# Audio block: attention scores from per-head query-key products, 120 tokens per softmax tile, a new order of work, output projection in fp32

**Trace summary.** The page is one execution under the profiler, slowest core; times in us unless marked ns, Lnnn a source line. Parts: engine busy times, 40 slices in busy tenths (PEclk is TensorE's granted clock), DMA queues, the critical chain, the costliest instruction groups (busy, mean ns, idle before and its releaser), DMA issues.

```text
span 168.9 us, 3370 instructions
## 1 busy us (share of the span) xinstructions
PE 147.6 (87%) x1319; PEld 112.9 (67%) x1319; DVE 121.6 (72%) x244; ACT 87.3 (52%) x195; POOL 61.3 (36%) x78
## 2 busy tenths in 40 slices
PE   1999999999999889987776989298999497999993
PEld 1659999988788767776654867286565375544472
DVE  0159866356889998999999999953879999821121
ACT  3102343744089678768975993374896555500000
POOL 6700000000004434467353899930557566400000
PEclk9999999999999999999999999759999999999999
DMA  5999778285000007000000000000000000011111
GB/s 186 233 386 414 294 267 349 58 359 210 5 4 0 4 2 252 0 4 4 0 2 2 0 4 0 0 0 0 0 4 2 0 0 0 4 62 62 62 62 62
DMA packets 3471, 14.18 MB, mean 84 GB/s; under 512 B 512, under 2 KB 768, under 8 KB 3072
## 3 DMA queue, kind: packets, MB, share of 16 engines
q1 hardware_dynamic: 3456, 13.98, 22.7%
HBM read 12.67 MB, written 1.31 MB: 83 GB/s over the span
## 4 chain that ended last, share of the span: by engine, by line
PE 46%; DVE 44%; ACT 4%; issue 3%; DMA 2%; POOL 1%; DVEq 0%; POOLq 0%; ACTq 0%
PE bank L873 29%; PE o_ps L873 14%; DVE gl L844 5%; DVE e L694 4%; DVE mx L691 4%; DVE qproj L686 4%; DVE ssum L699 3%; DVE otl L742 3%; DVE qfc L686 2%; DVE ms L707 2%; DVE bnst L758 2%; DVE wo_l L733 2%; DMA wpos<-w_pos 2%; DVE lshift L770 2%; DVE lx L763 2%
## 5 line engine op out<-in xcount | busy, mean ns | idle before, releaser
L364 POOL TENSOR_TENSOR e<-e,ratio 128x256 f32<-128x256 f32 x11 | 6.7, 613 | 59.1 <-DVE ratio L701 59.0
L873 PE MATMUL bank<-zth,qfc 128*128 128x256 f16 (+2 forms) x84 | 22.3, 294 | 4.2 <-DVE ztl L751 2.1
L399 POOL TENSOR_TENSOR squ<-rel 128x384 f32<-128x384 f32 (+1 forms) x20 | 17.8, 892 | 18.0 <-ACT rel L582 11.2
L873 PE MATMUL bank<-ztl,qfc 128*128 128x256 f16 (+2 forms) x84 | 22.3, 293 | 0.0
L873 PE MATMUL o_ps<-qproj,gh 128*128 128x512 f16 (+1 forms) x60 | 19.6, 343 | 0.0
L873 PE MATMUL o_ps<-qproj,gl 128*128 128x512 f16 (+1 forms) x60 | 19.5, 344 | 0.0
L873 PE MATMUL bank<-wc,wqkv_s 128*128 128x129 f32 x160 | 19.3, 274 | 0.0
L873 PEld LDWEIGHTS bank<-wc,wqkv_s 128*128 128x128 f32 x160 | 18.7, 191 | 0.6 <-issue 0.5
L844 DVE TENSOR_TENSOR gl<-squ,gh 128x384 f16<-128x384 f32 (+1 forms) x20 | 16.6, 832 | 2.5 <-ACT gh L526 2.5
L866 DVE SCALAR_TENSOR_TENSOR orow<-o_ps,sout,h 128x512 f32<-128x512 f32 (+1 forms) x6 | 4.0, 661 | 14.6 <-PE o_ps L873 14.6
L873 PEld LDWEIGHTS bank<-zth,qfc 128*128 128x128 f16 x84 | 8.3, 99 | 9.0 <-ACT rel L582 3.7
(11 more groups left out here) (151 smaller groups left out, 354.1 us busy)
## 6 DMA issues: line engine op xcount, KB each, us to landing
wqkv_s<-wqkv SPq DMA_DIRECT2D x10, 512.0 KB, 10.2
fc_raw<-w_fc SPq DMA_DIRECT2D x1, 2560.0 KB, 9.6
proj_raw<-w_proj SPq DMA_DIRECT2D x1, 2560.0 KB, 11.1
wo_s<-wo SPq DMA_DIRECT2D x1, 1024.0 KB, 4.8
out<-orow SPq DMA_DIRECT2D x4, 256.0 KB, 2.0
pt<-xT SPq DMA_DIRECT2D x1, 320.0 KB, 3.2
wpos<-w_pos SPq DMA_DIRECT2D x1, 258.0 KB, 2.7
wcol<-w_col SPq DMA_DIRECT2D x1, 256.0 KB, 3.5
```

The source lines that it names most:

```text
L364: link(pool.tensor_tensor(eg[:, NHP:, :], eg[:, NHP:, :], ratio[:, g % 3, :].unsqueeze(2).to_broadcast([P, NHP, GP]), ALU.mult))
L399: pool.tensor_tensor(squ[k % 2][:, 0:n_tok], r_, r_, ALU.mult).then_inc(squ_rdy, 1)
L873: return pe.matmul(o, l, r, start=start, stop=stop, skip_group_check=True)
```

**Starting point.**

| what | before |
|---|---|
| time, median of 3 (lowest to highest) | 171.62 us (169.61 to 171.88) |
| span of the profiled execution | 168.9 us |
| time of the profiled execution itself | not listed apart from the three |
| PE / weight loads busy | 147.6 / 112.9 us |
| DVE / ACT / POOL busy | 121.6 / 87.3 / 61.3 us |
| chain that ended last | PE 46%, DVE 44%, ACT 4%, issue 3% |
| mean granted TensorE clock | 0.980 |

**Task.**

```python
h = patches @ W.T + b                                  # 640 x 512
x = layernorm(h)
q, k, v = x @ wq.T, x @ wk.T, x @ wv.T                 # 1024, 1024, 512 wide
attn = softmax(q_c @ k_c.T / 8 + causal)               # 16 score sets c, 64 channels each
attn = attn[:8] - attn[8:] * lam
o = attn @ v; o = o * rsqrt(mean(o*o over 8) + 1e-6) * (1 - L_INIT)
h = h + o @ wo.T
y = layernorm(h)
t = relu(y @ ternary(w_fc).T) ** 2                     # 1280 wide
out = h + t @ ternary(w_proj).T
```

**Change tried.** The queries' folded weights of one score set are multiplied with the keys' folded weights (`a_heads`, 64 deep), which gives a 128 x 128 matrix for each set. It is split, applied to the raw patches (`project`, 32 uses of three matmuls, as many as before) and the result meets the patches scaled by the keys' normalization factor (`scores`, 128 deep, fp32). A tile holds 4 blocks of 30 keys (3 series), with 16 sets of 30 queries beside each other; VectorE transposes it in blocks of 32 x 32. Mask and bias terms come in by one more matmul, whose operand is gathered by 32 small transfers. A tile is now 120 tokens, so there are six. The value bias comes in by a matmul and ScalarE evicts the values. Root factors are ln and exp with one Newton step on GpSimd. The output projection takes fp32 operands. The FFN halves are 2 and 3 token tiles, and the order of work on every engine is written out. The fillers between attention groups are gone; six stand at the start.

```diff
-BATCHES = ((0, 3), (3, 6))
-FFN_TILES = ((0, 3), (3, TT))
+FFN_TILES = ((0, 2), (2, 5))
...
-            def transpose_piece(f):
-                for c in range(2):
-                    last = pe.transpose(m_acc[f % 4][:, c * P:(c + 1) * P], mt[:, 2 * f + c, 0:P], ident[:, :])
+            def a_heads(f, *free):
+                for i in range(2):
+                    j = 2 * f + i
+                    for r in range(2):
+                        w = slice(DH * r, DH * r + DH)
+                        mm(bank[A_BANK[f][r]][:, FWS * i:FWS * i + FW], mt[w, j, 0:P], mt[w, NH + j, :], True, True)
...
+            def project(i, c, *free):
+                mm(o, ah[:, c, 0:P], ph[:, d, 0:SUB], True, False)
+                mm(o, ah[:, c, 0:P], pl[:, d, 0:SUB], False, False)
+                mm(o, al[:, c, 0:P], ph[:, d, 0:SUB], False, True).then_inc(y_mm, 1)
...
-                mm(s_acc[g % 2], ident_b[:, :], mask[:, :, :].rearrange("p c k -> p (c k)"), True, False)
-                for c in range(NPAIR):
-                    for r0 in (0, GP):
-                        last = mm(s_acc[g % 2][r0:r0 + GTOK, c * GP:c * GP + GTOK], qt[r0:r0 + GP, c, t],
-                                  kt[r0:r0 + GP, c, t], False, c == NPAIR - 1)
+                mm(o, rg[:, T, :, :].rearrange("p s q -> p (s q)"), mw[:, :, :].rearrange("p c q -> p (c q)"), True, False)
+                out3 = o.rearrange("p (c q) -> p c q", q=Q)
+                for s, m in subs(T):
+                    t0 = T * TTOK + s * SUB
+                    last = mm(out3[Q * s:Q * s + m, :, 0:m], xr[:, t0:t0 + m],
+                              yh[:, :, (c0 + s) * SUB:(c0 + s) * SUB + m], False, s == len(subs(T)) - 1)
...
+            for c in range(NC):
+                sp.dma_start(mw[0:2 * NSUB, c, 0:SUB].bitcast(F32), wh[c:c + 1, :, :].bitcast(F32)).then_inc(ld_w, 16)
+            sp.wait_ge(wl_rdy, 2)
+            for c in range(NC):
+                sp.dma_start(mw[2 * NSUB:3 * NSUB, c, 0:SUB].bitcast(F32), wl[c:c + 1, :].bitcast(F32)).then_inc(ld_w, 16)
...
-                        dve.tensor_tensor(v[:, half, :], ring[u % 3], cv_b[:, :], ALU.add).then_inc(kv_ev, 1)
+                act.activation(v[:, T, :], bank[V_BANK[T]], ACT.Copy, scale=rq[:, T:T + 1]).then_inc(v_ev, 1)
...
+            def e_rows(T):
+                dve.transpose(e[T % 3][:, :, :].rearrange("p c k -> p (c k)"), bank[S_BANK[T]]).then_inc(st_rdy, 1)
+            def transpose_a(T):
+                dve.transpose(aT[T % 2][:, :, :].rearrange("p j k -> p (j k)"),
+                              a[T % 2][:, :, :].rearrange("p j k -> p (j k)")).then_inc(at_rdy, 1)
...
-                        last = dve.tensor_tensor(
-                            otl[:, 2 * j:2 * j + 2, w],
-                            ot_acc[T % 2][:, (2 * i + j) * P:(2 * i + j + 1) * P].rearrange(
-                                "p (h q) -> p h q", q=GP)[:, :, 0:GTOK],
-                            ot[:, 2 * j:2 * j + 2, w].bitcast(F32), ALU.subtract)
+                    last = dve.tensor_copy(ot[:, :, t0:t0 + TTOK].rearrange("p j (s q) -> p j s q", q=SUB),
+                                           o_[:, :, :, 0:SUB])
...
-                    mm(wo_acc[i % 2], ot[:, k, t], wo_h[k][:, :], k == 0, False)
-                    mm(wo_acc[i % 2], ot[:, k, t], wo_l[:, k, :], False, False)
-                    last = mm(wo_acc[i % 2], otl[:, k, t], wo_h[k][:, :], False, k == KD - 1)
+                    last = mm(bank[WO_BANK[i]], ot[:, k, t], wo_s[:, k, :], k == 0, k == KD - 1)
...
-            def keep_busy(n):
-                for _ in range(n):
-                    mm(wo_acc[0][:, 0:P], ones[:, :], mean_w[:, :], True, True)
...
+            def z_factors(i):
+                pool.wait_ge(lexp2_rdy, i + 1)
+                x0, x1 = lt[:, i:i + 1], lg[:, i:i + 1]
+                link(pool.tensor_tensor(x1, x0, x0, ALU.mult))
+                link(pool.tensor_tensor(x1, x1, lx[:, i:i + 1], ALU.mult))
+                link(pool.tensor_scalar(x1, x1, -0.5, 1.5, ALU.mult, ALU.add))
+                link(pool.tensor_tensor(linv[:, i:i + 1], x1, x0, ALU.mult))
+                link(pool.tensor_tensor(x1, stat2[:, i, 0:1], linv[:, i:i + 1], ALU.mult))
+                pool.tensor_scalar(lshift[:, i:i + 1], x1, -1.0, None, ALU.mult).then_inc(shift_rdy, 1)
...
+            ternary_fc(0)
+            residual(2)
+            o_transposed(4)
+            ternary_fc(1)
+            z_lo(0)
+            ternary_fc(2)
...
+            project_out(3, (on_rdy, 5))
+            transpose_z(1, (h1_rdy, 2))
+            transpose_o(5, (ot_act, 2))
+            project_out(4, (thr_rdy, 1))
+            ffn_up(0, (on_rdy, 6))
+            ffn_up(1, (h1_rdy, 3))
...
+            ffn_up(19, (rel_rdy, 12))
+            ffn_down(0, (rel_rdy, 13))
```

More of the change, by code:

```diff
@@ L47 @@
 TT = TOK // P
[L48 to L54, removed]
+SUB = 3 * NPATCH
+Q = 32
+NS = P // Q
+NT = -(-TOK // (NS * SUB))
+TTOK = NS * SUB
+NSUB = -(-TOK // SUB)
 QKV = 5 * D
@@ L189, in audio_block @@
[L189 to L193, removed]
+        re = region(8736)
+        pt = at("pt", [P, TOK], F32, re)
+        wcol = at("wcol", [P, D], F32, re + 2560)
@@ new lines, in audio_block @@
+        rs = region(4096)
+        rt = at("rt", [P, TOK], F32R, rs)
+        osq = [at(f"osq{i}", [P, D], F32, rs + 2048 * i) for i in range(2)]
+        ro = region(6144)
+        wh = at("wh", [NC, 2, NSUB * SUB], F32R, ro)
+        vdiag = at("vdiag", [P, KD, P], F32, ro)
+        on = [at(f"on{i}", [P, D], F32, ro + 2048 * i) for i in range(3)]
+        qfc = at("qfc", [P, KD, HID], F16, region(2 * KD * HID))
+        rqp = region(2 * HC * D)
+        qproj = at("qproj", [P, HC, D], F16, rqp)
@@ L399, in _ @@
                 pool.tensor_tensor(squ[k % 2][:, 0:n_tok], r_, r_, ALU.mult).then_inc(squ_rdy, 1)
+            for i in range(0, 4):
+                bias_q(i)
+            bias_bb()
+            u_cols()
+            scale_x()
+            r_select()
+            r_rows()
+            v_diag()
+            combine(0)
+            combine(1)
+            rms_arg(0)
+            combine(2)
+            rms_factors(0)
+            normalize(0)
+            rms_arg(1)
+            combine(3)
+            rms_factors(1)
+            normalize(1)
+            rms_arg(2)
+            rms_factors(2)
+            normalize(2)
+            combine(4)
+            rms_arg(3)
+            combine(5)
+            rms_factors(3)
+            normalize(3)
+            rms_arg(4)
+            z_factors(0)
+            rms_factors(4)
+            normalize(4)
+            above_fc(3)
+            rms_arg(5)
+            z_factors(1)
+            rms_factors(5)
+            normalize(5)
+            ternary_fc(3)
+            for i in range(2, 5):
+                z_factors(i)
+            for i in range(0, 20):
+                square(i)
         @block.scalar
@@ L477, in output, with squares @@
+            def squares(T):
+                m = rows(T)
                 act.wait_ge(av_mm, T + 1)
@@ new lines, in _ @@
+            patches_hi()
+            for i in range(0, 3):
+                mt_copy(i)
+            a_hi(0)
+            for i in range(3, 8):
+                mt_copy(i)
+            evacuate(0, 0)
+            a_hi(1)
+            r_root()
+            evacuate(0, 1)
+            evacuate(0, 2)
+            a_hi(2)
+            a_hi(3)
+            evacuate(0, 4)
+            sign_fc(0)
+            r_copy()
+            w_hi()
+            evacuate(0, 12)
+            abs_fc(0)
+            evacuate(0, 13)
@@ new lines, in _ @@
+            evacuate(0, 14)
+            sign_fc(1)
+            mt_copy(8)
+            abs_fc(1)
+            mt_copy(9)
+            evacuate(1, 0)
+            evacuate(1, 1)
+            evacuate(1, 2)
+            sign_fc(2)
+            v_hi()
+            cv_hi()
+            exps(0)
+            exps(1)
+            evacuate(1, 4)
+            evacuate(1, 6)
+            evacuate(1, 7)
+            evacuate(1, 8)
+            evacuate(1, 10)
+            evacuate(1, 11)
+            evacuate(1, 12)
@@ new lines, in _ @@
+            evacuate(1, 3)
+            v_evac(0)
+            evacuate(1, 5)
+            v_evac(1)
+            exps(2)
+            evacuate(1, 13)
+            squares(0)
+            output(0)
+            v_evac(2)
+            abs_fc(2)
+            rms_root(0)
+            squares(1)
+            output(1)
+            exps(3)
+            v_evac(3)
+            v_evac(4)
+            rms_root(1)
+            squares(2)
+            output(2)
+            v_evac(5)
+            o_transposed(0)
@@ new lines, in _ @@
+            sign_fc(3)
+            exps(4)
+            rms_root(2)
+            squares(3)
+            output(3)
+            exps(5)
+            abs_fc(3)
+            sign_proj(0)
+            abs_proj(0)
+            rms_root(3)
+            sign_proj(1)
+            squares(4)
+            output(4)
+            abs_proj(1)
```

(390 more changed lines are left out.)

1307 lines of the change are left out of this document (591 added, 716 removed).

**Forecast.** The prediction took VectorE to set the pace from the first scores on, with a latency-bound third stretch; 171.6 - 16 (VectorE's path) - 4 (earlier scores) + 2 (fp32 matmuls) gave about 153 us, range 145 to 163.

**Effect.** Run time went up by 2.9%.

| | before | after |
|---|---|---|
| time, median (lowest to highest) | 170.64 us (169.61 to 171.88) | 175.50 us (174.98 to 177.05) |
| span of the profiled execution (its own time, after: 174.98) | 168.9 us | 173.3 us |
| PE / DVE busy | 147.6 / 121.6 us | 142.0 / 94.3 us |
| ACT / POOL busy | 87.3 / 61.3 us | 87.2 / 72.0 us |
| mean granted TensorE clock | 0.980 | 0.931 |

The change made the kernel slower: the ratio of after to before is 1.0293, 95% interval 1.0234 to 1.0351. The 170.64 us of before is the median of four runs; the 171.62 us above was that of the first three. VectorE has 27.3 us less work all the same.

What follows compares the result with a forecast made beforehand.

Steps and rivals of the forecast that it cites:

- The step that failed: Ahead of the scores: products of the weights are no longer transposed before use, so the first scores come 4 us sooner.
- the work that VectorE sheds: From the first scores on: softmax passes, value additions, output splitting, evictions and root factors leave VectorE, 16 us off the path.
- the price of the fp32 matmuls: Output projection: 20 fp32 matmuls take 17.8 us where 60 split ones would take 13; 2 us counted as exposed.
- The rival that was named: Scores and after: serial score matmuls (18 us), no fillers, low clock, GpSimd chains; 174 us; within 2% 0.06, slower 0.06.
- GpSimd's chains: Part of the no-gain case: long GpSimd chains, with the low clock, put the end at 174 us; no size of their own.

**Why the prediction was wrong.**

The forecast was 153 us, faster; the kernel took 175.50 us in place of 170.64.

**Main cause.** The terms that the new score matmul needs are gathered by 32 small transfers, which SyncE issues one by one at 0.78 us each, from 37.87 to 62.83 us. Until the last has landed, TensorE waits 19.6 us, and the other engines stand with it but for 0.62 us of ScalarE. With the same terms brought by three transfers through a scratch tensor the kernel took 155.72 us, 0.917 of the time before; with the gather left out it took 154.89 us; with only 16 of the 32 transfers 166.45 us; with all 32 issued half by SyncE and half by ScalarE, and nothing large beside them, 168.75 us. So about 20 us of the 175.50 are these issues: it is the number of transfers that counts, since the same 120-byte runs landed 2.90 us after the start of a single issue. The Trainium skill says it in "DMA: Bandwidth & Descriptors", section "Rules for kernel authors": many small transfers are to be coalesced into a large one. This case's trace agrees, with 26.2 us from the first issue to the first score for 32 transfers and 7.3 us for three.

**The step that failed.** The prediction said that the products of the weights are no longer transposed before use, "so the first scores should come 4 us sooner". It counted what left the path there and not what came onto it: the gather stood in the sum at nothing, without a reason. The first score matmul started at 44.2 us before and at 64.1 us after. The trace before held half of the price. Two of SyncE's issues there, and the matmul that opens each group's scores, with its first and last start:

```profile
1.15 0.42 SPq L292 DMA_DIRECT2D pt<-xT  x1
2.57 0.43 SPq L295 DMA_DIRECT2D b_b<-b  x1
```

```profile
L873 PE MATMUL bank<-mask,ident_b x11: 379/389/391, 44.2 to 74.7; 128*128 128x512 bf16 x11
```

Single issues there take mostly 0.33 to 0.43 us; at 0.43 us, 32 of them make 13.8 us. With the start of 37.9 us and the landing of 1.9 us that the trace of after shows, that alone would by this estimate have put the first scores at about 53.5 us, some 9 us later than before. The rest, 0.78 in place of 0.43 us, no row of before could show.

**The term was also mis-sized without the gather.** With the terms left out the first scores start at 45.1 us, and with three transfers at 45.9 us: 0.9 and 1.7 us later than before, not 4 us sooner. (The end of the folding ahead of it moved by 0.8 to 2.6 us between runs, so the 0.9 us is no finding, but 4 us sooner is not there.) TensorE's rows up to the first scores go the same way: 3.8 us of transposes are gone there, but the products of the weights take 2.9 us and the matmuls of the bias terms 3.8 us.

**What was right in part: the work that VectorE sheds.** The prediction took 16 us off VectorE's path and gave 2 back for the fp32 output projection, 14 us net behind the first scores. With three transfers, the way from the first score work to the end of the span took 154.0 - 45.9 = 108.1 us, before 168.9 - 44.2 = 124.7 us: 16.6 us less. So the gain is there, and the price of the fp32 matmuls held too: four of 512 columns took 3.67 us at the full clock, where the prediction's rate gives 3.56. That the size came near is partly chance. Behind the first scores VectorE shed 23.4 us (97.1 to 73.6 us busy), not 16, and the way became only 16.6 us shorter, because other engines hold it there: TensorE, which was busy 30.43 of 33.00 us in the first attention stretch already before, has 72% of the chain in the run with three transfers, GpSimd 12% and VectorE 7%. That kernel's 155.72 us is 2.7 us from the predicted 153, and this too is chance: the first scores came 1.7 us later in place of 4 us sooner, 5.7 us the wrong way, and the rest gained 2.6 us more than the 14.

**The rival that was named was wrong too.** The strongest way to no gain was put at 174 us: score matmuls one behind the other, and a low clock without the filler matmuls. The number is near, the reason is not. In the run with three transfers, at the full clock, the first tile's four score matmuls of 480 columns, two records each, stand in the timeline of TensorE as

```profile
45.94 0.47 PE L1161 MATMUL bank<-mw,rg 128*128 128x512 f32 x1 [0.61 <-DMA mw<-scr]
46.33 1.01 PE L1161 MATMUL bank<-yq,xr 128*30 128x480 f32 x8
47.27 0.41 PE L1161 MATMUL bank<-ph,ah 128*128 128x300 f32 x1
```

about 1 us for four, where one behind the other they would take 0.83 us each by the rate of the folding pieces (1.79 us for 8 of 129 columns). The clock did fall, but as a consequence of the wait: it is granted at 0.50 from 49 us until 68.7 us, while TensorE stands idle and for 4.6 us after. The first 27 matmul records behind the wait took 6.19 us, and 4.09 us in the run with three transfers, where the clock had not fallen; so the low clock adds 2.1 us to the 19.6 us. Without the wait the missing fillers cost the clock nothing in sum: worked out from the mean granted clocks, some 6.8 us stand at the lower level with three transfers (0.978 over 154.0 us), and as many before (0.980 over 168.9 us).

**GpSimd's chains.** That rival also named the long GpSimd chains, and there it had a point that the main wait hides. With three transfers the chain that ended last runs on GpSimd alone, but for short gaps, from 78.7 to 99.2 us, through normalization factors and a threshold pass of 4.79 us between them; before, GpSimd held 1% of the chain. Of the 5.4 us before 100.5 us TensorE stands idle for 4.1, its granted clock is 0.50 from 100 to 103 us, and the last four matmuls of the output projection take 5.94 us in place of 3.67. So part of what left VectorE came back on GpSimd. What this costs in all is not shown; no run puts that pass or those factors elsewhere.

**What to carry to other kernels.**

Count the transfers of a gather as well as their bytes; at the few KB of these it was the number alone that mattered. On a path where nothing else can run, the price is the number of issues times an issue's time in SyncE's own timeline, plus one landing. If a matrix must be turned between partitions, a store to device memory and one gathering load (here 7.3 us in all) can beat many direct transfers (26.2 us). And when a diff moves a small side product onto the path of the main one, follow that product to its last wait before trusting a sum of the work that was taken away.

**What the runs showed of the hardware that was not expected.**

- A single issue of a transfer mostly took SyncE 0.31 to 0.44 us where the source had 16 partitions or lay in device memory, and 0.73 to 0.74 us, 0.78 with its gap, where the source was a single partition; from ScalarE 0.77 us. The bytes made no difference: 5.2 KB took 0.74 us and 2.6 KB 0.73. The Trainium skill, in "DMA: Bandwidth & Descriptors", section "Why a DMA increments its semaphore by 16 and not by 1", says that a transfer on fewer than 16 DMA engines leaves the remaining semaphore counts to the issuing sequencer. Whether that holds for these transfers, and whether it is what lengthens their issues, no run here shows.
- Two sequencers issue side by side: SyncE's issues stayed at 0.74 us beside ScalarE's of 0.77 us (ScalarE's alone were not measured). But they share the DMA engines: with the 3.6 MB of large loads issued from SyncE 2 to 3 us ahead, the last small transfer from ScalarE landed after 8.61 us, with the large loads held back after 1.90 us. The Trainium skill, same page, section "Issuing engines are not separate DMA queues", says that transfers of different issuing engines run on the same 16 DMA engines and interleave, and that a second issuer only saves issue time; the traces agree. It calls that time usually small beside the transfer; here it was not, with 0.73 of the 1.86 us from the start of an issue to the landing of its 2.6 KB.
- Four fp32 matmuls of 30 output partitions each, with different moving operands, took about 1 us together, little more than one of them would by the rate of the 128-wide ones (0.83 us).
